# Four of ten groups sorted by column, five groups ahead of the first period, and another form of VectorE's sort operations

### What does this kernel compute?

```python
def spmm(h):                                  # 200,000 edges, h is 12500 x 128
    return jax.ops.segment_sum(adj_val[:, None] * h[adj_col], adj_row, num_segments=N)
h = E
acc = E
for _ in range(2):
    h = _l2norm(spmm(h))
    acc = acc + h
graph_item_embs = acc / 3
hidden = graph_item_embs[items]
seq_hidden = jnp.take_along_axis(hidden, alias_inputs[..., None], axis=1)
hs = jnp.sum(seq_hidden * mask, axis=1) / jnp.sum(mask, axis=1)
nh = jnp.tanh(jnp.concatenate([pos_b, seq_hidden], axis=-1) @ w1)
nh = jax.nn.sigmoid(nh @ glu1_w.T + glu1_b + (hs @ glu2_w.T)[:, None, :])
sess_emb = jnp.sum((nh @ w2 * mask) * seq_hidden, axis=1)
scores = 12 * _l2norm(sess_emb) @ _l2norm(graph_item_embs).T
```

### Which lines change?

A period now has ten groups, six direct and four sorted; there are 19 periods instead of 15, and five direct groups are summed ahead of the first one (`alone`), during which the first period is sorted. Direct full groups go from 135 to 119 for each layer. The units, the parts of the sort and the normalisation get new slots. On VectorE many `tensor_tensor` operations of the sort (and three others of the second layer) become `scalar_tensor_tensor` with a factor of 1. Some small tables move to other places in SBUF.

```diff
-    DIRECT = 9
+    DIRECT = 6
     PART = 4
     SPAN = DIRECT + PART
     PERIODS = FULL // SPAN
-    ITERS = PERIODS * DIRECT // SETS
-    EG = 2 * SPAN
+    ALONE = FULL - PERIODS * SPAN
+    STEPS = DIRECT // SETS
+    NDIRECT = ALONE + PERIODS * DIRECT
+    TAIL_SET = NDIRECT % SETS
+    EG = ALONE + 2 * SPAN
...
-            slots = DIRECT - LATE
-            if not first:
-                return range(UNITS * m // DIRECT, UNITS * (m + 1) // DIRECT)
-            if m < LATE:
-                return range(0)
-            return range(UNITS * (m - LATE) // slots, UNITS * (m - LATE + 1) // slots)
+        def units_of(m):
+
+            return range(UNITS * m // DIRECT, UNITS * (m + 1) // DIRECT)
...
-        SORT = {"prepare": 0, "rank": 1, "eighths": {2: (0, 1), 3: (2,), 4: (3, 4), 5: (5,), 6: (6, 7)},
-                "decode": 7, "place": 8}
-        SORT_FIRST = {"prepare": 0, "rank": 0, "eighths": {0: (0, 1), 1: (2, 3, 4, 5, 6, 7)}, "decode": 1, "place": 2}
-        SORT_SECOND = {"prepare": 2, "rank": 3, "eighths": {3: (0,), 4: (1, 2), 5: (3, 4), 6: (5, 6), 7: (7,)},
-                       "decode": 7, "place": 8}
+        SORT = {"prepare": 0, "rank": 1, "eighths": {1: (0,), 2: (1, 2, 3), 3: (4, 5, 6), 4: (7,)}, "decode": 4, "place": 5}
+        SORT_ALONE = {"prepare": 0, "rank": 1, "eighths": {1: (0, 1), 2: (2, 3, 4, 5, 6, 7)}, "decode": 3, "place": 4}
...
-            QUAD_SLOTS = {1: {"rows": (2, 6), "total": (3, 7), "products": (4, 8), "unit": (5, 8)}, 0: {"rows": (2, 6)}}
+            QUAD_SLOTS = {"rows": (1, 4), "total": (2, 5), "products": (2, 5), "unit": (3, 5)}
+
+            def alone(layer):
+                for m in range(ALONE):
+                    j = m % SETS
+                    sum_group(layer, j, used(layer, j) + m // SETS, acc_at(layer, max(0, m - SETS + 1)))
+                    if layer == 0:
+                        sort_sums(0, m, SORT_ALONE)
+                        if m == 2:
+                            weights()
+                pe.wait_ge(loaded["E"] if layer == 0 else loaded["h1"], 16 * (PIECES + 1 - layer))
+                pe.wait_ge(wt_sb, 2)
+                spread_columns(layer, 0, 0)
 
             def period(layer, i, first=False, final=False):
                 if not first:
                     if layer == 0:
-                        pe.wait_ge(sorted_groups, i)
+                        pe.wait_ge(sorted_groups, i + 1)
                     ready = ready_quads(pe, i)
                 for m in range(DIRECT):
-                    j = m % SETS
-                    free = m - SETS if m >= SETS else m + DIRECT - SETS - ADDS
-                    sum_group(layer, j, i * (DIRECT // SETS) + (used(layer, j) + m // SETS),
-                              i * ADDS + (acc_at(layer, free) + 1))
-                    for u in units_of(m, first):
+                    free = m - SETS if m >= SETS else (m - SETS if first else m - SETS - 1)
+                    sum_group(layer, (ALONE + m) % SETS, direct_use(layer, i, m), add_place(layer, i, free + 1))
+                    for u in units_of(m):
                         unit(layer, i, u, first, final)
-                    if layer == 0:
-                        if first:
-                            sort_sums(i, m, SORT_FIRST)
-                            sort_sums(i + 1, m, SORT_SECOND)
-                            if m == 2:
-                                weights()
-                        elif not final:
-                            sort_sums(i + 1, m, SORT)
+                    if layer == 0 and not final:
+                        sort_sums(i + 1, m, SORT)
...
-                v.tensor_tensor(block_hot, eblock_i.unsqueeze(2).broadcast_to([P, EDGES, BLK]),
-                                iota[:, 0:BLK].unsqueeze(1).broadcast_to([P, EDGES, BLK]), ALU.is_equal).then_inc(sort_step, 1)
+                v.scalar_tensor_tensor(block_hot, eblock_i.unsqueeze(2).broadcast_to([P, EDGES, BLK]), 1.0,
+                                       iota[:, 0:BLK].unsqueeze(1).broadcast_to([P, EDGES, BLK]), ALU.mult, ALU.is_equal
+                                       ).then_inc(sort_step, 1)
...
-                    v.tensor_tensor(run[:, :, r, :], run[:, :, r - 1, :], hot[:, :, r, :], ALU.add).then_inc(sort_step, 1)
+                    v.scalar_tensor_tensor(run[:, :, r, :], run[:, :, r - 1, :], 1.0, hot[:, :, r, :], ALU.mult, ALU.add
+                                           ).then_inc(sort_step, 1)
...
-                v.tensor_tensor(order, order, block_hot, ALU.mult).then_inc(sort_step, 1)
+                v.scalar_tensor_tensor(order, order, 1.0, block_hot, ALU.mult, ALU.mult).then_inc(sort_step, 1)
...
-                v.tensor_tensor(slot_hot[:, k, :, :], iota[:, 1:P + 1].unsqueeze(1).broadcast_to([P, 4, P]),
-                                erank[:, es].unsqueeze(2).broadcast_to([P, 4, P]), ALU.is_equal).then_inc(sort_step, 1)
-                v.tensor_tensor(recs[:, k, :, 0:BLK], block_hot[:, es, :],
-                                ecode[:, es].unsqueeze(2).broadcast_to([P, 4, BLK]), ALU.mult).then_inc(sort_step, 1)
-                eval_ = val[:, bass.ds(n * (SPAN * Q) + (DIRECT * Q + 4 * e), 4)]
-                v.tensor_tensor(recs[:, k, :, BLK:2 * BLK], block_hot[:, es, :],
-                                eval_.unsqueeze(2).broadcast_to([P, 4, BLK]), ALU.mult).then_inc(sort_step, 1)
+                v.scalar_tensor_tensor(slot_hot[:, k, :, :], iota[:, 1:P + 1].unsqueeze(1).broadcast_to([P, 4, P]), 1.0,
+                                       erank[:, es].unsqueeze(2).broadcast_to([P, 4, P]), ALU.mult, ALU.is_equal
+                                       ).then_inc(sort_step, 1)
...
-            QUAD_SLOTS = {"rows": (3, 7), "unit": (4, 8), "split": (5, 8)}
+            QUAD_SLOTS = ({"rows": (2, 5)}, {"rows": (1, 4), "unit": (2, 5), "split": (3, 5)})
```

More of the change, by code:

```diff
@@ L42, in session_graph_scores @@
     PERIODS = FULL // SPAN
-    ITERS = PERIODS * DIRECT // SETS
-    EG = 2 * SPAN
+    ALONE = FULL - PERIODS * SPAN
[3 more added lines that the diff above has]
+    EG = ALONE + 2 * SPAN
     PIECES = 5
-    assert TAIL > 0 and FULL % SPAN == 0 and DIRECT % SETS == 0 and PERIODS >= 4
+    assert TAIL > 0 and DIRECT % SETS == 0 and PERIODS >= 4 and ALONE > SETS
     CB = 2 * P
@@ L58, in session_graph_scores @@
     ADDS = DIRECT + 1
-    NA = PERIODS * ADDS + 1
+    NA = ALONE + PERIODS * ADDS + 1
     QB = 4
@@ L147, in session_graph_scores @@
         plus_one = take(1)
+        slow_i, nwin_i, nwide_i = (take(NG, 1).bitcast(I32) for _ in range(3))
         take = carve(temps)
@@ L327, in used @@
         def used(layer, j):
-            return layer * (ITERS + (1 if j == 0 else 0))
+            return layer * ((NDIRECT + SETS - j) // SETS)
         def acc_at(layer, a):
@@ L345, in chunks_at, with direct_group, direct_use, add_place @@
             return layer * PERIODS * BLK + min(u * CU, BLK)
-        LATE = 4
-        def units_of(m, first):
-            slots = DIRECT - LATE
-            if not first:
-                return range(UNITS * m // DIRECT, UNITS * (m + 1) // DIRECT)
-            if m < LATE:
-                return range(0)
-            return range(UNITS * (m - LATE) // slots, UNITS * (m - LATE + 1) // slots)
+        def units_of(m):
+            return range(UNITS * m // DIRECT, UNITS * (m + 1) // DIRECT)
+        def direct_group(i, m):
+            return i * SPAN + (ALONE + m if m < DIRECT else ALONE + SPAN + m - DIRECT)
+        def direct_use(layer, i, m):
+            j = (ALONE + m) % SETS
+            return i * STEPS + (used(layer, j) + (ALONE + m) // SETS)
+        def add_place(layer, i, m):
+            return i * ADDS + acc_at(layer, ALONE + m)
         S_ORDER, S_RANK, S_CODE, S_ALL = 15, 22, 53, 58
@@ L581, in _ @@
                     pool.wait_ge(h_stored, 16 * (QUADS + 1))
-                with pool.Fori(0, ITERS) as i:
+                with pool.Fori(0, NDIRECT // SETS) as i:
                     for j in range(SETS):
                         gather_group(table, j, used(layer, j) + i)
-                gather_group(table, 0, used(layer, 0) + ITERS, TP, TQ)
+                for j in range(NDIRECT % SETS):
+                    gather_group(table, j, used(layer, j) + NDIRECT // SETS)
+                gather_group(table, TAIL_SET, used(layer, TAIL_SET) + NDIRECT // SETS, TP, TQ)
                 pool.wait_ge(tables_ready, 1)
@@ L611, in sum_group @@
                     s = j * Q + k
-                    unused = layer if j == 0 and k >= TQ else 0
+                    unused = layer if j == TAIL_SET and k >= TQ else 0
                     pe.wait_ge(landed[s], 16 * (use + (1 - unused)))
@@ L641, in block_sums @@
                 if u == 0:
-                    pe.wait_ge(acc_done, i * ADDS + acc_at(layer, 0))
+                    pe.wait_ge(acc_done, add_place(layer, i, 0))
                 pe.wait_ge(bsel_ready, i * BLK + chunks_at(layer, u + 1))
@@ L649, in unit @@
             def unit(layer, i, u, first, final):
```

(110 more changed lines are left out.)

48 lines of the change are left out of this document (26 added, 22 removed).

### Where does the old version spend its time?

How to read it: one execution, slowest core, us unless ns; L and a number is a source line. 1 busy time by engine, 2 the same in 40 slices (tenths; PEclk the granted TensorE clock), 3 DMA queues, 4 the chain that set the end, 5 groups by cost and what they waited for, 6 DMA issues and landing times.

```text
span 3327.4 us, 60800 instructions
## 1 busy us (share of the span) xinstructions
PE 2708.3 (81%) x17381; PEld 2315.5 (70%) x17382; DVE 1883.9 (57%) x5953; ACT 1416.4 (43%) x2927; POOL 2396.0 (72%) x2376
## 2 busy tenths in 40 slices
PE   4899888888888888885988898888888888825667
PEld 3888777777777777773877777777777777713334
DVE  7675657656667665643555556655465455425444
ACT  2444334434344343441644454444445445423444
POOL 7677777777777777775777777777777777647640
PEclk7999999989999999985999999989899999956778
DMA  8222122212222212224222222222222222259995
GB/s 148 48 53 54 49 52 54 55 49 55 50 52 53 55 49 53 55 56 130 56 60 71 61 71 64 68 62 67 59 71 67 61 71 71 56 73 93 142 152 186
DMA packets 220989, 237.40 MB, mean 71 GB/s; under 512 B 118062, under 2 KB 169352, under 8 KB 220776
## 3 DMA queue, kind: packets, MB, share of 16 engines
q0 software_dynamic: 78976, 168.25, 24.9%
q1 hardware_dynamic: 141800, 67.10, 7.3%
HBM read 190.32 MB, written 44.87 MB: 71 GB/s over the span
## 4 chain that ended last, share of the span: by engine, by line
POOL 62%; issue 22%; PE 9%; DMA 3%; DVE 2%; ACT 1%; POOLq 0%; another core or an unknown queue 0%; DVEq 0%; SPq 0%; ACTq 0%
POOL arena L545 59%; POOL gnat L545 3%; PE py L634 2%; PE win L645 2%; DMA gnat<-gm_scratch,cidx 1%; DMA arena<-gm_scratch,cidx 1%; PE win L614 1%; PE pt L678 1%; PE py L614 0%; PE py L818 0%; DVE arena L1205 0%; PE win L851 0%; PE win L853 0%; PE win L852 0%; ACT temps L946 0%
## 5 line engine op out<-in xcount | busy, mean ns | idle before, releaser
L545 POOL DMA_INDIRECT arena<-in_L_rec_E,idx_ring x1084 | 1153.5, 1064 | 345.5 <-issue 327.3
L545 POOL DMA_INDIRECT arena<-h_scratch,idx_ring x1084 | 1049.7, 968 | 351.6 <-issue 328.9
L1227 DVE TENSOR_SCALAR stages<-arena,stages 128x288 f32<-128x288 f32 x1470 | 548.2, 433 | 862.8 <-PE win L645 852.7
L634 PE MATMUL py<-gnat,arena 128*128 128x128 f32 x5880 | 849.5, 305 | 4.1 <-ACT arena L926 4.1
L634 PEld LDWEIGHTS py<-gnat,arena 128*128 128x128 f32 x5880 | 794.8, 217 | 6.3 <-ACT arena L926 5.0
L645 PE MATMUL win<-stages 128*128 128x288 f32 x2940 | 792.4, 412 | 0.2 <-DVE stages L1227 0.2
L1205 DVE TENSOR_SCALAR arena<-arena 128x128 f32<-128x128 f32 x2176 | 591.8, 360 | 175.3 <-issue 111.9
L614 PE MATMUL win<-arena 128*128 128x128 f32 x2896 | 485.9, 310 | 192.2 <-DMA arena<-h_scratch,idx_ring 115.7
L645 PEld LDWEIGHTS win<-stages 128*128 128x128 f32 x2940 | 543.4, 196 | 117.9 <-DVE stages L1227 0.3
L614 PEld LDWEIGHTS win<-arena 128*128 128x128 f32 x2896 | 406.6, 210 | 261.0 <-DMA arena<-h_scratch,idx_ring 141.2
L912 ACT ACTIVATE arena<-pm,stages 128x512 f16<-128x512 f32 x780 | 474.0, 659 | 117.0 <-PE pm L624 108.4
(11 more groups left out here) (211 smaller groups left out, 1876.6 us busy)
## 6 DMA issues: line engine op xcount, KB each, us to landing
scores<-stages SPq DMA_DIRECT2D x24, 768.0 KB, 21.9
arena<-in_L_rec_E,idx_ring POOLq DMA_INDIRECT x1084, 2.5
arena<-h_scratch,idx_ring POOLq DMA_INDIRECT x1084, 2.5
gm_scratch<-temps SPq DMA_DIRECT2D x48, 256.0 KB
h_scratch<-temps SPq DMA_DIRECT2D x24, 256.0 KB
small<-in_L_rec_E SPq DMA_DIRECT2D x24, 256.0 KB
scores<-arena SPq DMA_DIRECT2D x8, 768.0 KB, 4.1
arena<-gm_scratch,cidx POOLq DMA_INDIRECT x100, 15.4
```

The costliest lines, as they stand in the source:

```text
L545: nc.gpsimd.indirect_dma_start(dst, None, src, bass.IndirectOffsetOnAxis(ap=index, axis=0)).then_inc(s, 16)
L634: last = mm(brow_ps[:, c * D:(c + 1) * D], oh[:, h, c * P:(c + 1) * P], gnat_b[:, 2 * b + h, :], start=h == 0, stop=h == 1)
L1227: v.tensor_scalar(bsel[:, u % 2, c, :], iota, brow[:, at], bval[:, at], ALU.is_equal, ALU.mult).then_inc(bsel_ready, 1)
```

### How long did it take before?

| | before |
|---|---|
| time, median of 3 | 3325.06 us |
| profiled execution, its own time | 3329.53 us |
| its span | 3327.4 us |
| mean granted TensorE clock | 0.886 |
| TensorE matmul (PE) busy | 2708.3 us (81%) |
| GpSimd (POOL) busy | 2396.0 us (72%) |
| VectorE (DVE) busy | 1883.9 us (57%) |
| ScalarE (ACT) busy | 1416.4 us (43%) |
| indirect gathers, first / second layer | 1084 / 1084 recorded |

### What was predicted before the run?

TensorE was to bound both layers: 3325 before, plus 90 us for the first layer, minus 9 for the second, is 3406, taken as 3385 for a longer full clock; range 3280 to 3465 us in 8 of 10 cases.

### Faster or slower?

Change in run time: +3.8%.

The kernel after takes 3452.29 us (median of four, 3446.70 to 3457.57) against 3325.82 us; the ratio is 1.0382, 95% interval 1.0368 to 1.0396. It is 127 us slower. The profiled execution took 3446.70 us, with a span of 3444.7 us.

The account below looks back on a forecast made before the run.

Parts of the forecast that it names:

- the bound moves from the gathers to TensorE: Both layers: with 48 gathers a period instead of 72, and 19 periods instead of 15, TensorE sets the pace.
- the term for TensorE's waits in the first layer: First layer: VectorE is late with the sort at the rank and first eighth; TensorE waits 8 us a period.
- The work was put at 72 us: First layer, each period: TensorE's work is 77 us after direct groups, taken as 72 because waits for gathers mostly go.
- the 55 us for the groups ahead: First layer: 40 gathers ahead of the periods add 55 us to 1520, giving 1575.
- 15 times 99, or 1485 us: First layer before the change: 15 periods of 99 us, 1485, against 1575 after, so 90 us slower.
- In the second layer the forecast was 1371 us: Second layer after the change: 19 periods of 69.5 us, 1320, plus 51 for 40 gathers ahead.
- The higher clock itself: Second layer: TensorE runs at a higher clock, one of the reasons its period falls from 81 us busy to 69.5.
- 15 times 92: Second layer before the change: 15 periods of 92 us, 1380, against 1371 after, so 9 us faster.
- The 21 us taken off the sum at the end: Whole kernel: the sum of 3406 us was taken as 3385, since TensorE may hold the full clock for longer.
- The waits for gathers before the change: First layer: TensorE's waits for gathers, each followed by a lower clock, mostly go; part of going from 77 to 72 us.
- The scalar form: VectorE's operations rewritten as scalar_tensor_tensor: counted as nothing.
- The way to the other side that was named: Second unit hides the preparation wait, rank keeps up: periods 73 and 68 us, kernel near 3250 us; no separate chance.

### Why was the prediction partly right, and where it was wrong?

The forecast was 3385 us, up to 3465, with slower as the likelier side; the kernel took 3452 us.

That the bound moves from the gathers to TensorE was right. GpSimd's 1.37 us a gather had set the first layer's pace; after the change GpSimd waited 362 us there for sets to become free, and TensorE never waited for a gather in 400 us of the steady part.

The main cause of the loss is the first layer, 176 us longer, and in it TensorE's waits for VectorE's sort together with the half clock that follows them. Over twelve whole periods one took 86.2 us, 73.0 of work and 13.2 of idle time. With the same work, and only TensorE's parts of the sort placed one unit or half a slot later, it took 72.6 us, 69.4 and 3.2, and the kernel 3195 us, a ratio of 0.964 (0.962 to 0.966) where the change had 1.038. That takes back 246 us, more than the whole loss of 127.

The step that failed is the term for TensorE's waits in the first layer, put at 8 us a period in the words "I keep 8 us". It measured about 13 us of idle time in all: 4.2 at the preparation, 3.8 at the check for overflow, 1.4 at the transpose, about 2 at the eighths, and about 1.5 for a one-hot of ScalarE. The prediction named the preparation, the rank and the first eighth and left out the transpose and ScalarE. In a slot with two units VectorE makes eight selections, and stands 4.7 us for one of TensorE's block sums, before it can start the rank. The work was put at 72 us against 73.0. Both together are 6 us, times 19 periods some 115 us: the stage took 1692 us where 1575 had been forecast. That 19 times 86.2 plus the 55 us for the groups ahead is 1693 is partly luck, since the last period has no sort and the stage holds an end that no term covers.

Part of that error was hidden. The side before was put at 15 times 99, or 1485 us, where the stage took 1516, because what stands outside the periods was left out. So the first layer came out 86 us slower than forecast (176 against 90), and not 117.

In the second layer the forecast was 1371 us, measured 1370.5, and that agreement is luck: the period was 67.6 us instead of 69.5, at a granted clock of 1.00 where it had been 0.91 before the change, and the 36 us that this makes in 19 periods are as much as the time outside the periods that was left out. The higher clock itself was forecast. The layer was expected to be 9 us faster and was 54 us faster, since the stage before took 1425 us and not 15 times 92, again for the time outside the periods. So the 45 us too few that were counted for the second layer hid half of the error in the first.

The 21 us taken off the sum at the end, because the clock might hold longer, rested on no row. In the first layer the clock was 0.95, not 1.00. With them the forecast was 60 us slower, without them 81, where 127 were measured. The waits for gathers before the change were said to be followed by a lower clock each; in its trace a series of them was (0.50 behind four within 5 us), and single ones of about 1 us were not.

The scalar form was counted at nothing. It makes the 16-bit operations slower (974 to 1792 ns, and 267 to 367 ns seven times), 1.5 us a period. Put back alone in the changed kernel the old form brought about 10 us (ratio 1.035 against 1.038, intervals overlapping a little), since TensorE's busy time rose as its idle time fell; put back in the kernel with the waits moved it brought 26 us, all of the 1.5 us a period; put into the kernel before, the scalar form cost 9 us. It did not make the gathers shorter (1075 against 1064 ns).

The way to the other side that was named, in which the second unit hides the preparation and the rank keeps up, did not happen in this kernel. Its mechanism was sound: with TensorE's parts of the sort moved, a period took 72.6 us where 73 had been named, and the kernel took 3195 us, below the 3250 given for it.

### What carries over to other kernels?

In this kernel a wait on an engine with slack cost nothing, and the same kind of wait cost its full length and the slow clock behind it once that engine set the pace. The kernel before had 7.2 us a period of it, and taking it out made it no faster (ratio 1.002). So a change that moves the bound to another engine has to be followed by a look at every place where that engine waits for a helper. Give each hand-over there a stretch of other work before the result is needed, and look at all such places at once: moving only the first brought 60 us of 246. And once they are moved, the helper's own work counts again: the quicker form of VectorE's operations was worth 10 us before the move and 26 us after it.

### What was not expected of the hardware?

The half clock is a cost of its own that depends on where the waits fall. In the kernel after, a direct group took 3.76 us behind a wait of 4.8 us, and about 2 us when no wait was near. With only the first wait moved, the half clock appeared behind the next wait of 5.2 us and again behind a wait of only 1.4 us (3.62 and 3.48 us a group). With the old form of VectorE's operations put back in the kernel after, idle time fell by 1.4 us a period and busy time grew by as much. With TensorE's parts of the sort moved the clock was 1.00 in the steady part, and 3.6 us of busy time a period were gone, with the same number of multiplications. Why 1.4 us were enough in one place, while in the kernel after the same wait left the next group at full speed (1.95 us), was not settled.
